# Layer 1 of a two-layer convolution kernel: channel groups loaded by twos in runs of 1 KB, statistics from the same tiles, corner taps on GpSimd

**Profiler page.** The page is one execution under the profiler, slowest core; times in us unless marked ns, Lnnn a source line. Parts: engine busy times, 40 slices in busy tenths (PEclk is TensorE's granted clock), DMA queues, the critical chain, the costliest instruction groups (busy, mean ns, idle before and its releaser), DMA issues. The chain is left out here.

```text
span 1236.7 us, 12831 instructions; the slowest of 8 cores (1216.2 to 1236.7 us)
## 1 busy us (share of the span) xinstructions
PE 929.0 (75%) x4424; PEld 638.1 (52%) x4424; DVE 933.3 (75%) x1166; ACT 855.6 (69%) x994; POOL 721.8 (58%) x451
## 2 busy tenths in 40 slices
PE   3856046888888888888888885059878899969996
PEld 2634034666666666656666654024333343459986
DVE  1668948999999999999999996146776668953323
ACT  0757856777877787787778772126767589868874
POOL 0255667787787778777877871034334355436544
PEclk9877567999999999999999997579999999989998
DMA  5779894435452643546264410799999968545677
GB/s 164 265 226 308 282 317 115 128 99 177 128 180 79 191 128 109 167 128 190 80 179 128 125 58 34 207 219 240 225 223 226 230 170 196 128 170 205 209 254 253
DMA packets 128366, 220.76 MB, mean 178 GB/s; under 512 B 4996, under 2 KB 98206, under 8 KB 120350
## 3 DMA queue, kind: packets, MB, share of 16 engines
q1 hardware_dynamic: 128302, 219.94, 63.5%
HBM read 147.83 MB, written 72.09 MB: 178 GB/s over the span
## 5 line engine op out<-in xcount | busy, mean ns | idle before, releaser
L1094 PE MATMUL pC<-xn,tp 112*128 112x512 f32 x512 | 236.8, 618 | 34.3 <-DMA tp<-in_taps 32.2
L1300 POOL TENSOR_SCALAR xn<-xg,rstd_x,nmr_x 112x1024 f32<-112x1024 f32 (+1 forms) x128 | 120.9, 964 | 209.9 <-DMA xg<-x 99.0
L1094 PEld LDWEIGHTS pC<-xn,tp 112*128 112x128 f32 x512 | 97.9, 197 | 162.4 <-issue 114.0
L891 POOL TENSOR_TENSOR fa<-fi,stage 128x1024 f32<-128x1024 f32 x32 | 76.0, 2375 | 126.7 <-ACT fi L715 126.7
L619 PE MATMUL pZ<-first,xnT 128*128 128x256 f32 x512 | 134.5, 386 | 0.0
L727 ACT ACTIVATE ot<-pZ 128x1024 f32<-128x1024 f32 x32 | 62.9, 1965 | 102.4 <-PE pZ L634 102.4
L1400 ACT ACTIVATE hT<-dT,bias_o,scale_o 64x512 f32<-64x512 f32 x128 | 100.1, 782 | 33.7 <-PE dT L1373 32.0
L1429 POOL TENSOR_TENSOR x1t<-x1t,b_o 128x512 f32<-128x512 f32 x64 | 80.6, 1308 | 72.6 <-DMA x1t<-x1n 72.6
L619 PEld LDWEIGHTS pZ<-first,xnT 128*128 128x128 f32 x512 | 99.3, 194 | 22.6 <-issue 0.7
L1146 ACT ACTIVATE zt<-pC 64x512 f32<-64x512 f32 x128 | 75.7, 592 | 49.6 <-PE pC L1094 47.1
L653 PE MATMUL pZ<-av,kept 128*128 128x512 f32 x128 | 70.5, 633 | 52.2 <-ACT fi L715 44.6
(11 more groups left out here) (154 smaller groups left out, 2429.5 us busy)
## 6 DMA issues: line engine op xcount, KB each, us to landing
xg<-x SPq DMA_DIRECT2D x32, 896.0 KB, 12.3
stage<-in_x SPq DMA_DIRECT2D x8, 2048.0 KB, 11.0
stage<-in_x SPq DMA_DIRECT2D x16, 1024.0 KB, 6.7
stage<-btabs SPq DMA_DIRECT2D x64, 256.0 KB, 6.6
x<-ot SPq DMA_DIRECT2D x8, 2048.0 KB
x1t<-x1n SPq DMA_DIRECT2D x16, 1024.0 KB, 6.6
out_y<-x1t SPq DMA_DIRECT2D x16, 1024.0 KB, 8.7
xs<-x SPq DMA_DIRECT2D x29, 512.0 KB, 9.1
```

Of the source, the lines that this page charges most:

```text
L891: g.tensor_tensor(w2c(fa[par][:, :]), f, pair(tables[:, 0, :]), ALU.mult).then_inc(p_done, 1)
L1094: last = pe.matmul(pC[c % NPS][:, :], tp[g % NTP][:, cc, dist, :], xn[g % 2][:, cc, :, :, dist:dist + K], start=dist == 0, stop=dist == 1)
L1300: p.tensor_scalar(view(dst[:, 0, 0, b, to:to + 1], [B * (K + 1), BLK], [BLK * B * (K + 1), CG], [1, k1 - k0]), src[:, :, b, :, k0:k1], rst ...
```

**Old kernel.**

- profiled execution: 1238.59 us, span 1236.7 us on the slowest core (1216.2 to 1236.7 over the cores)
- busy shares of the span: TensorE 75%, VectorE 75%, ScalarE 69%, GpSimd 58%
- layer 1, 900 to 950 us: TensorE 43.1 us busy, VectorE 32.5, ScalarE 31.8, GpSimd 18.8, granted clock 0.97, 225 GB/s
- DMA share in the slices of that stretch: 9 tenths or more
- loads of `xg`, `xs`, `tp` in layer 1: 32 x 896 KB in packets of 512 B, 29 + 3 x 512 KB, 32 x 448 KB

**Reference program.**

```python
# x = x + L1(_gn(x)); _gn normalises over 32 groups of 4 channels, per image
gate_A = sigmoid(ifft_real(gA_f[None] * x_f))     # 7x7 circular convolutions
gate_B = sigmoid(ifft_real(gB_f[None] * x_f))
b_spatial = ifft_real(B_f[None] * x_f)
a_t = a_spatial * gate_A                          # a_spatial is not zero on 7x7 pixels only (the corner)
b_t = b_spatial * gate_B
log_z = -softplus(-a_t); log_coeffs = -softplus(a_t)
log_values = log_z + log(softplus(b_t) + EPS)     # the same at all T = 8 steps
h_final = exp(heinsen_scan_log(log_coeffs, log_values)[-1])
return h_final @ W_out + b_out
```

**Change tried.**

`x1` is laid out by duos of groups (eight channels), so that both its store and its loads have runs of 1 KB. `xg` holds a duo; `xs` and its reads are gone, and `bn_stats` reads the even blocks of `xg` on all 128 partitions. There are 16 batches of statistics, one for each duo, each at fixed pairs ahead of its use. `xn` has three buffers. The corner taps act on the raw input, on GpSimd, two instructions for each tap; the normalisation is put into the sigmoid's scale and bias.

```diff
+DUO = 2 * B * CG * (W // 8)
-                            dst = x1[:, row:row + h1 - h0, r, :, :, :].rearrange("g h b c k -> h g (b c k)")
-                            sp.dma_start(dst, ot[h0:h1, :, :, :, :].rearrange("p g b c k -> p g (b c k)")).then_inc(x1_out, 16)
+                            dst = x1[:, row:row + h1 - h0, r, :].rearrange("d h n -> h d n")
+                            sp.dma_start(dst, ot[h0:h1, :, :, :, :].rearrange("p (d e) b c k -> p d (e b c k)", e=2)).then_inc(x1_out, 16)
...
-    BATCHES = ((0, 3), (3, 5), (5, 9), (9, 13), (13, 19), (19, 25), (25, 32))
+    DUOS = G // 2
+    BATCHES = tuple((2 * d, 2 * d + 2) for d in range(DUOS))
     AHEAD = 2
-    NTP, NXS = 2, 2
+    NTP, NXN = 2, 3
-        xg = [sb(f"xg{i}", [KIN, BLK, B, CG, K]) for i in range(2)]
-        xs = [sb(f"xs{i}", [P, R * B * CG * K]) for i in range(NXS)]
-        xn = [sb(f"xn{i}", [KIN, CG, BLK, B, K + 1]) for i in range(2)]
+        xg = [sb(f"xg{i}", [P, BLK, 2, B, CG, K]) for i in range(2)]
+        xn = [sb(f"xn{i}", [KIN, CG, BLK, B, K + 1]) for i in range(NXN)]
...
+        for n in range(AHEAD, DUOS):
+            ready = n * 2 * PG
+            counts[ready - 7], means_at[ready - 6], vars_at[ready - 5], roots_at[ready - 4], scales_at[ready - 4] = (n,) * 5
-        PER = -(-TAPS * TAPS // (COEF_AT - 1 - CORNER_AT))
+        TAPS_FROM = 9
+        PER = -(-TAPS * TAPS // (G - 2 - TAPS_FROM))
...
-            def load_stats(g):
...
-            def load_x(g):
-                if g >= 2:
-                    sp.wait_ge(xn_done, KN * (g - 1))
-                src = dram(x1[g], 0, [B * CG * K, KIN], [OH * R * B * CG * K, BLK], [1, B * CG * K])
-                sp.dma_start(xg[g % 2][:, :, :, :, :].rearrange("p e b c k -> p e (b c k)"), src).then_inc(xg_in[g % 2], 16)
+            def load_x(d):
+                if d >= 2:
+                    sp.wait_ge(xn_done, KN * 2 * (d - 1))
+                for odd, lanes in ((0, P), (1, KIN)):
+                    src = dram(x1[d], odd * OH * R * DUO, [DUO, lanes], [2 * OH * R * DUO, BLK // 2], [1, DUO])
+                    dst = view(xg[d % 2][0:lanes, odd, 0, 0, 0, 0:1], [2 * DUO, BLK // 2], [1, DUO])
+                    sp.dma_start(dst, src).then_inc(xg_in[d % 2], 16)
...
-                if q % PG == 1 and q // PG + 3 < G:
-                    load_x(q // PG + 3)
+                if q % (2 * PG) == 0 and q // (2 * PG) + 2 < DUOS:
+                    load_x(q // (2 * PG) + 2)
...
                 if i == 0:
-                    act.wait_ge(v_c, 4 + TAPS * TAPS)
-                    act.activation(flat(acc[:, :, :, :]), flat(acc[:, :, :, :]), ACT.Sigmoid).then_inc(a_c, 1)
+                    act.wait_ge(p_c, 2 * TAPS * TAPS - 1)
+                    act.wait_ge(v_c, 6)
+                    for b in range(B):
+                        act.activation(acc[:, :, :, b], acc[:, :, :, b], ACT.Sigmoid, bias=ntc[:, b:b + 1], scale=rc[:, b:b + 1]).then_inc(a_c, 1)
...
-            def count(g):
-                i, loads, _ = xs_use(g)
-                v.wait_ge(xs_in[i], loads * 16)
-                for b in range(B):
-                    v.bn_stats(st[:, b, g, :], xs[i][:, :, b, :]).then_inc(counted, 1)
+            def count(d):
+                v.wait_ge(xg_in[d % 2], 32 * (d // 2 + 1))
+                for e in range(2):
+                    for b in range(B):
+                        stripes = view(xg[d % 2][:, 0, e, b, 0, 0:1], [2 * DUO, BLK // 2], [1, CG * K])
+                        v.bn_stats(st[:, b, 2 * d + e, :], stripes).then_inc(counted, 1)
...
         @block.gpsimd
         def _(p):
+            def corner_tap(i):
...
+                p.tensor_scalar(part, win, tap, None, ALU.mult).then_inc(p_c, 1)
+                p.wait_ge(p_c, 2 * i)
+                p.tensor_tensor(out, out, part, ALU.add).then_inc(p_c, 1)
...
+                if e == 0:
+                    p.wait_ge(v_st, sn_(d, "nmr"))
+                    p.wait_ge(xg_in[d % 2], 32 * (d // 2 + 1))
+                if g >= NXN:
+                    p.wait_ge(conv_done, CG * (g - NXN + 1))
...
+                if g >= TAPS_FROM:
                     for i in range(taps_done, min(taps_done + PER, TAPS * TAPS)):
                         corner_tap(i)
...
-    nc = bacc.Bacc("TRN2", target_bir_lowering=False, num_devices=1)
+    nc = bacc.Bacc("TRN2", target_bir_lowering=False, num_devices=1, dynamic_dma_scratch_size=1024)
```

More of the change, by code:

```diff
@@ L925, in layer1 @@
     PG = CG // 2
-    BATCHES = ((0, 3), (3, 5), (5, 9), (9, 13), (13, 19), (19, 25), (25, 32))
+    DUOS = G // 2
+    BATCHES = tuple((2 * d, 2 * d + 2) for d in range(DUOS))
     AHEAD = 2
-    MOST = 8
-    FIRST_GROUPS = BATCHES[AHEAD - 1][1]
-    NTP, NXS = 2, 2
+    MOST = 2
+    NTP, NXN = 2, 3
     with ExitStack() as ctx:
@@ L943, in layer1 @@
         sn = [sb(f"sn{i}", [P, NB, PIX]) for i in range(2)]
-        sn_parts = [flat(sn[i][:, 2 * k:2 * k + 2, :]) for i in (1, 0) for k in range(2)]
-        xs = [z.rearrange("p (r b n) -> p r b n", r=R, b=B) for z in [xs[i][:, :] for i in range(NXS)] + sn_parts[0:FIRST_GROUPS - NXS]]
         st = sb("st", [P, B, G, 6])
@@ L956, in layer1 @@
         cn = sb("cn", [C, CORNER, CORNER, B])
+        tapsum, ntc = sb("tapsum", [C, 1]), sb("ntc", [C, B])
+        taken = [sb(f"taken{i}", [C, TAPS, TAPS * B]) for i in range(2)]
         acc, c1, c2 = (sb(n, [C, TAPS, TAPS, B]) for n in ("acc", "c1", "c2"))
@@ L962, in layer1 @@
         xc_in = sem("xc_in")
-        xg_in, xs_in = ([sem(f"{n}{i}") for i in range(m)] for n, m in (("xg_in", 2), ("xs_in", FIRST_GROUPS)))
+        xg_in = [sem(f"xg_in{i}") for i in range(2)]
         tp_in = [sem(f"tp_in{i}") for i in range(NTP)]
@@ L967, in layer1 @@
         counted, pe_st, a_st, v_st = sem("x1_counted"), sem("pe_stats"), sem("a_stats"), sem("v_stats")
-        pe_c, a_c, v_c = sem("pe_corner"), sem("a_corner"), sem("v_corner")
+        pe_c, a_c, v_c, p_c = sem("pe_corner"), sem("a_corner"), sem("v_corner"), sem("p_corner")
         block = ctx.enter_context(nc.Block())
@@ L980, in layer1 @@
         LEAD = 2
[L981 to L987, removed]
+        counts, means_at, vars_at, roots_at, scales_at = {}, {}, {}, {}, {}
+        for n in range(AHEAD, DUOS):
+            ready = n * 2 * PG
+            counts[ready - 7], means_at[ready - 6], vars_at[ready - 5], roots_at[ready - 4], scales_at[ready - 4] = (n,) * 5
         CORNER_IN = 12
-        CORNER_AT = max(scales_at) + 2
+        CHANNEL_AT = max(scales_at) + 1
         COEF_AT = PAIRS - 3
-        PER = -(-TAPS * TAPS // (COEF_AT - 1 - CORNER_AT))
+        TAPS_FROM = 9
+        PER = -(-TAPS * TAPS // (G - 2 - TAPS_FROM))
         def logged(n):
             return range(max(n * NB - 1, 0), min((n + 1) * NB - 1, PAIRS))
[L997 to L1002, removed]
         def part(t, n):
@@ L1035, in load_taps @@
                 sp.dma_start(tp[g % NTP][:, :, :, :], taps[g]).then_inc(tp_in[g % NTP], 16)
-            for g in range(*BATCHES[0]):
-                load_stats(g)
             load_x(0)
-            for g in range(BATCHES[0][1], BATCHES[AHEAD - 1][1]):
-                load_stats(g)
             load_taps(0)
@@ L1044, in _ @@
             load_taps(1)
-            for g in counts[0]:
-                load_stats(g)
-            load_x(2)
             for b in range(B):
@@ L1055, in _ @@
                     load_taps(q // PG + 1)
-                for g in counts.get(q, ()) if q else ():
-                    load_stats(g)
-                if q % PG == 1 and q // PG + 3 < G:
-                    load_x(q // PG + 3)
+                if q % (2 * PG) == 0 and q // (2 * PG) + 2 < DUOS:
+                    load_x(q // (2 * PG) + 2)
         @block.tensor
@@ L1093, in _ @@
                 for dist in range(2):
-                    last = pe.matmul(pC[c % NPS][:, :], tp[g % NTP][:, cc, dist, :], xn[g % 2][:, cc, :, :, dist:dist + K],
+                    last = pe.matmul(pC[c % NPS][:, :], tp[g % NTP][:, cc, dist, :], xn[g % NXN][:, cc, :, :, dist:dist + K],
                                      start=dist == 0, stop=dist == 1)
@@ L1129, in coefficients @@
                 if i == 0:
-                    act.wait_ge(v_c, 4 + TAPS * TAPS)
-                    act.activation(flat(acc[:, :, :, :]), flat(acc[:, :, :, :]), ACT.Sigmoid).then_inc(a_c, 1)
+                    act.wait_ge(p_c, 2 * TAPS * TAPS - 1)
+                    act.wait_ge(v_c, 6)
+                    for b in range(B):
+                        act.activation(acc[:, :, :, b], acc[:, :, :, b], ACT.Sigmoid, bias=ntc[:, b:b + 1], scale=rc[:, b:b + 1]).then_inc(a_c, 1)
                 if i == 1:
-                    act.wait_ge(v_c, 4 + TAPS * TAPS + 1)
+                    act.wait_ge(v_c, 6 + 1)
                     act.activation(flat(s["corner"][:, :, :, :]), flat(acc[:, :, :, :]), ACT.Sigmoid).then_inc(a_c, 1)
@@ L1156, in _ @@
                                    ACT.Copy).then_inc(a_c, 1)
-                if q == CORNER_AT:
```

(62 more changed lines are left out.)

**Effect.** The kernel now needs 1.6% less time.

The kernel after takes 1219.97 us (median of four runs, 1218.91 to 1222.75), the kernel before beside it 1239.47 us. The ratio is 0.9838, 95% interval 0.9802 to 0.9874: 19.5 us less. The profiled execution took 1218.91 us; its slowest core has a span of 1216.6 us, against 1236.7. Executions in which one die ran at a lower granted clock are left out of every time and interval in this document.

The account below looks back on a forecast made before the run. Layer 1 was taken as bound by TensorE, 220 us for 64 channel pairs, plus 37 us lost, mostly waiting for taps in a full DMA queue. 1238.6 - 27 - 3 + 21 = about 1230 us, between 1213 and 1250.

Parts of the forecast that it names:

- Most of the taps wait should go, minus 27: Layer 1: with 16 MB of second reads and half the other loads' packets removed, most of 32.2 us taps waits go, minus 27.
- The store that ends layer 0 saves 3 us: End of layer 0: store issue to first load behind it takes 13.0 us; packets of 1 KB should save 3 us.
- The first matmul does not start earlier, as the loads before it stay near 3.9 MB: Start of layer 1: loads before the first matmul stay near 3.9 MB, so no gain.
- Nine more rounds of matmuls are 7 us: Layer 1, TensorE: fourteen rounds of statistics replace five, each about 0.8 us of small matmuls; nine more cost 7 us.
- TensorE stands some 1.2 us a round, 17 us in all: Layer 1: VectorE spreads statistics and finishes four pairs before the next product; TensorE stands 1.2 us, fourteen times, 17 us.
- plus 24 for the added statistics, less about 3 where the clock or the old waits overlap: Layer 1: 7 us of added matmuls and 17 us of stands make plus 24, less about 3 for overlap.
- the 21 us to be paid back: Layer 1: net cost of the added statistics in the forecast sum, plus 21 us.
- the discount for overlap: Layer 1: about 3 us taken off the added statistics where the clock or the old waits overlap.
- it was said to end at 1068 us with 37 us lost: Layer 1, about 811 to 1068 us: 220 us of full-clock matmuls, 37 us lost, 32.2 in taps waits, the rest lower clock.
- The strongest way to the other side: Layer 1: statistics chain through GpSimd's normalisation closes late in each duo; TensorE stands 3 us a round, adding 25 us: 1255.

**Why the prediction missed: the direction was right, the gain was more than twice the forecast.**

The prediction gave 1230 us (1213 to 1250), 8.6 us faster; measured were 1219.97, 19.5 us faster. The time is within the range and the direction right, but the size is not.

The main cause of the gain is that layer 1 no longer reads its input a second time for the statistics. With those reads put back as plain traffic, 23 loads of 512 KB that nobody uses, the changed kernel took 1244.8 and 1249.2 us; with them left out, the old kernel took 1208.6 and 1215.3 us against 1239. The reads stood in the one queue in which the taps of the next group also wait. Those can be issued only when a group has ended, since they have two buffers, and must land before the next ends, 7 to 8 us later. On the slowest cores they took 10.7 us in the median before and 5.0 after. They were not issued late: over all cores 0.3 us on the mean after their buffer was free before, less than 0.1 after. With VectorE's finishing moved by one pair, a duo of input was issued at 933.0 us and taps 1.4 us behind it; the data of the duo were there at 942.8, and TensorE could start on the taps at 944.4 only. The Trainium skill, page "DMA: Bandwidth & Descriptors", section "Queues, rings and completion order", says that on each DMA engine the descriptors of one issuer's ring are consumed in ring order; the trace agrees, as the taps came behind the duo, 10 us after their issue.

Point by point, on the slowest cores where nothing else is said:

- "Most of the taps wait should go, minus 27": right and near. It fell from 32.2 to 2.4 us, minus 29.8. The reason given was mixed, bytes and packets. Bytes were the part that counted: with the loads cut into runs of 512 B the kernel after still had a ratio of 0.9878 (0.9821 to 0.9936) against 0.9838, and convolutions of 254.2 against 254.5 us. The intervals of the two ratios would allow an effect of the runs of some 10 us; the length of the convolutions shows none.
- "The store that ends layer 0 saves 3 us": it saved 1.3 (11.7 against 13.0), and the first convolution gained nothing by it.
- "The first matmul does not start earlier, as the loads before it stay near 3.9 MB": those loads grew from 3,904 to 4,288 KB, and on the mean of the cores the first convolution starts 4.1 us later. This cost stood at nothing in the sum. On the slowest cores it is hidden (811.2 and 811.6 us).
- "Nine more rounds of matmuls are 7 us": near. Measured from start to start, the small matmuls took 5.8 us more.
- "TensorE stands some 1.2 us a round, 17 us in all": the mechanism was right, VectorE spreads, finishes four pairs and only then makes the product that frees a tile. Measured were 12 stands of 1.1 us, 12.9 us, of which the kernel before had 2.1 already: plus 10.8 where 17 stood.
- What failed is the step "plus 24 for the added statistics, less about 3 where the clock or the old waits overlap", that is the 21 us to be paid back. The stands were too large in it by 6.2 us and the matmuls by 1.2, and half clock was counted only as a part of a small discount. In fact the waits for taps had also kept TensorE at half clock: 20 matmuls at about 0.42 us extra before and 6 after are 6.0 us gained. With 10.8 for the stands and 5.8 for the matmuls, less 6.0, the term is 10.6, not 21.
- The experiment bears that out without this sum. On the mean of the cores the convolutions of the old kernel took 271.2 us, 248.5 without 23 of its second reads, and 254.5 in the kernel after. So the reads were worth 22.7 us, and everything that the change added to the stage cost 6 net. Its stands and small matmuls are 14.6 us longer than in the old kernel without the reads, but the waits for taps are 6.2 us shorter (4.3 against 10.5) and half clock 3.4: the discount for overlap was not 3 but near 9.
- The accounts of the stage were also wrong at the base: it was said to end at 1068 us with 37 us lost. The last convolution began at 1084.9. Above the 220 us of full speed were 34.3 us of waits, 8.5 of half clock, 5.1 for small matmuls and about 6 in short gaps, 54 in all, which fits 273.7. Had this sum been closed, the clock would have been seen as a term of its own.
- Of the 19.5 us, some 7 come from the slowest core drawing nearer to the others. The mean of the spans fell by 13.4 us. The slowest core before was one with long waits for taps (32.2 us where the cores had 19.6 to 32.6); after, they are 2.4 to 7.2 us on all cores and the spans lie close together. The forecast was worked out on that slowest core alone.

Of the clock the rows show this: after a wait of 7.6 us the old kernel's stretch from 834 to 838 us was granted 0.50, which is the level of 1.2 GHz, and it came back to 1.00 by 842:

```profile
830.00:834.00 4.00, 0.00 (x0) 0.00 (x0) 1.44 (x3) 0.63 (x1) 0.61 (x1) 0.50 1.10 242
834.00:838.00 4.00, 2.63 (x3) 1.17 (x4) 1.29 (x2) 0.00 (x0) 2.68 (x4) 0.50 1.08 293
842.00:846.00 4.00, 4.00 (x11) 1.63 (x10) 3.77 (x9) 3.97 (x3) 0.64 (x1) 1.00 1.09 233
```

The Trainium skill, page "TensorE: Matmul & The Clock Gate", section "What's actually happening", has the throttled state as the default and activity as what releases it; the stretches here agree: 0.50 in the later part of the wait and after it, 1.00 again once matmuls had run densely.

The strongest way to the other side was a late chain of statistics with stands of 3 us a round. It did not happen: each stand was at most 1.6 us on the slowest core.

Moving the corner taps did not matter: the old kernel without them had a ratio of 1.0029 (0.9990 to 1.0068).

The new stands look like 11 us to be had, and are not in this form: with VectorE's finishing of four pairs put one pair later they shrank to 0.8 us, but the kernel took 0.9970 of the time before (0.9931 to 1.0009), which is slower than the 0.9838 of the kernel after. TensorE then met the taps before they had landed (12.4 us of waits in place of 2.4), and 26 matmuls ran at half clock in place of 6.

**What to carry to other kernels.**

When a queue of loads is full, price a removed load by the waits of the load behind it that has the tightest deadline, and add the clock that these waits cost TensorE: count the matmuls at half clock and multiply by the extra distance between their starts, not by the extra length of their records, which overlap. Look at all cores, since the slowest one can gain more than the mean. Close the account of the stage (full speed, waits, clock, extras) to its measured length before you take parts from it. Before you remove a short stand, look which load lands just behind it.

**What the runs showed of the hardware.**

- Bytes weighed more than packets. With 84% more packets at the same bytes (52,654 against 28,575), the DMA share rose from 64 to 72% and no time was lost; 23 reads of 512 KB in runs of 4 KB put back (45.3 against 37.1 MB in the same stretch) took it to 82%, and the convolutions were 20 us longer.
- Late taps do not need full queues: at a share of 82%, with the reads put back, the waits for them were 17.2 us. Which load stands in front at the moment of issue seems to count more than the average; only the one case at 934 us was read closely.
- Two stands of 1.3 and 1.4 us left the granted clock at 1.00 in every stretch of 4 us from 926 to 958 us of the kernel after; with VectorE's finishing put one pair later, the stretch with a wait of 2.5 us for taps was granted 0.88 and the one behind it 0.69.
- GpSimd took 97 products and sums of 128x98 (0.39 to 0.54 us each as a rule) beside the normalisation without a wait of TensorE for `xn` above 0.3 us.
